# Spreading the last two batches' row sends over every second block, and writing the null rows later

**Profile.** How to read it: one execution, slowest core, us unless ns; L and a number is a source line. 1 busy time by engine, 2 the same in 40 slices (tenths; PEclk the granted TensorE clock), 3 DMA queues, 4 the chain that set the end, 5 groups by cost and what they waited for, 6 DMA issues and landing times.

```text
span 762.7 us, 20471 instructions
## 1 busy us (share of the span) xinstructions
PE 628.5 (82%) x7679; PEld 382.6 (50%) x7679; DVE 575.7 (75%) x1308; ACT 461.6 (61%) x757; POOL 423.5 (56%) x643
## 2 busy tenths in 40 slices
PE   2677989989988888888889888888868999999850
PEld 1433444444544444344434343444424999999850
DVE  2655678778778898898888988898854788666686
ACT  2035576666676656766667676666767566655424
POOL 5025566667566452433736555556685756754663
PEclk8567999999999999999999999999999999999995
DMA  6745645645725518070716253441012223322605
GB/s 195 192 112 106 160 104 131 169 118 109 175 72 119 152 33 202 24 197 4 196 32 173 56 157 71 131 99 55 12 59 54 68 61 89 100 75 65 209 13 166
DMA packets 57549, 82.22 MB, mean 108 GB/s; under 512 B 7672, under 2 KB 48096, under 8 KB 54380
## 3 DMA queue, kind: packets, MB, share of 16 engines
q1 hardware_dynamic: 53132, 72.45, 37.2%
q0 software_dynamic: 4320, 8.47, 3.7%
HBM read 43.55 MB, written 37.17 MB: 106 GB/s over the span
## 4 chain that ended last, share of the span: by engine, by line
PE 44%; DVE 20%; DMA 10%; issue 9%; ACT 8%; POOL 5%; SPq 2%; DVEq 0%; ACTq 0%; POOLq 0%
PE side_ps L1457 8%; PE pair_ps L1606 8%; PE pair_ps L1618 8%; DMA arena<-parts_dram 5%; PE pair_ps L1377 4%; PE pair_ps L1478 4%; ACT probs L745 4%; DVE row_max L916 3%; POOL rows_dram L662 2%; DVE row_max L918 2%; DMA rows_dram<-rows,row_at 2%; DMA arena<-shift_t 2%; DVE rest L939 2%; PE pair_ps L1402 2%; DVE row_max L921 2%
## 5 line engine op out<-in xcount | busy, mean ns | idle before, releaser
L745 ACT ACTIVATE probs<-pair_ps 128x1024 f32<-128x1024 f32 x272 | 275.7, 1021 | 127.2 <-PE pair_ps L1377 125.3
L1457 PE MATMUL side_ps<-probs,v_aug 128*32 128x256 f32 (+3 forms) x2048 | 162.5, 413 | 9.1 <-POOL probs L650 4.0
L1377 PE MATMUL pair_ps<-arena 50*128 50x256 bf16 (+3 forms) x1024 | 107.8, 287 | 26.3 <-DMA arena<-shift_t 7.1
L637 POOL TENSOR_SCALAR_AFFINE_SELECT probs<-probs 128x512 f32<-128x512 f32 x96 | 61.2, 637 | 119.9 <-ACT probs L745 118.9
L871 ACT ACTIVATE arena<-pair_ps,arena 128x128 f32<-128x128 f32 x284 | 81.1, 369 | 63.3 <-PE pair_ps L1606 61.7
L907 DVE TENSOR_REDUCE row_max<-pair_ps 128x4 f32<-128x768 f32 x96 | 89.1, 952 | 27.8 <-PE pair_ps L1411 27.1
L703 POOL DMA_INDIRECT outputs_dram<-arena x71 | 71.4, 1005 | 53.4 <-DVE arena L1262 41.5
L1377 PEld LDWEIGHTS pair_ps<-arena 50*128 50x128 bf16 x1024 | 32.4, 95 | 106.5 <-issue 43.0
L1606 PE MATMUL pair_ps<-arena 128*128 128x128 f32 x568 | 76.8, 279 | 6.6 <-issue 4.2
L916 DVE TENSOR_REDUCE row_max<-pair_ps 128x2 f32<-128x1024 f32 x64 | 76.5, 1219 | 7.6 <-PE pair_ps L1437 7.6
L1457 PEld LDWEIGHTS side_ps<-probs,v_aug 128*32 128x32 f32 x2048 | 47.7, 109 | 62.8 <-issue 35.9
(11 more groups left out here) (177 smaller groups left out, 1045.7 us busy)
## 6 DMA issues: line engine op xcount, KB each, us to landing
arena<-parts_dram SPq DMA_DIRECT2D x96, 192.0 KB
parts_dram<-parts SPq DMA_DIRECT2D x32, 384.0 KB, 3.2
parts_dram<-parts SPq DMA_DIRECT2D x32, 256.0 KB, 2.5
pack<-in_pack SPq DMA_DIRECT2D x8, 578.0 KB, 10.1
arena<-rows_dram SPq DMA_DIRECT2D x71, 65.0 KB, 1.8
parts_dram<-parts SPq DMA_DIRECT2D x32, 128.0 KB, 2.3
arena<-parts_dram SPq DMA_DIRECT2D x32, 128.0 KB
x_t<-in_x_t SPq DMA_DIRECT2D x8, 256.0 KB, 9.4
```

The lines of the kernel that those rows point to most:

```text
L745: nc.scalar.activation(probs[:, n % PROBS, :], pair_ps[RING_AT["score", n][0]][:, :, :].rearrange("p b t -> p (b t)"), ACT.Exp, scale=SCAL ...
L1377: last = nc.tensor.matmul(pair[:, r, col:col + width], k_st[u % STACKS][own, gs, j * P:(j + 1) * P], q_st[u % STACKS][own, gs, q0:q0 + wid ...
L1457: last = nc.tensor.matmul(o_ps[c * VHEAD:(c + 1) * VHEAD, q0:q0 + width], v_aug[u % 2][:, j, first:first + VHEAD], probs[:, slot, r * T + ...
```

**Starting point.**

- time, median of 3 (lowest to highest): 764.26 us (763.23 to 767.6)
- profiled execution, time and span: 764.44 us, 762.7 us
- PE busy: 628.5 us (82%)
- DVE busy: 575.7 us (75%)
- ACT busy: 461.6 us (61%)
- POOL busy: 423.5 us (56%)
- sends of rows (L662), 64: 63.8 us on POOL, mean 997 ns
- sends of results (L703), 71: 71.4 us on POOL, mean 1005 ns

**Reference program.**

```python
x = _layernorm(x + _L0_attn_ref(x, w_qkv, w_out))
...
x_resid = x + o @ w_o
xf = _layer_norm(x_resid, ln2_g, ln2_b).reshape(N, D)
top_w, top_i = jax.lax.top_k(softmax(xf @ w_gate), 2)
for e in range(8):
    gate_e = jnp.sum(jnp.where(top_i == e, top_w / top_w.sum(-1, keepdims=True), 0.0), axis=-1)
    out = out + gate_e[:, None] * (gelu(xf @ w1[e] + b1[e]) @ w2[e] + b2[e])
x = _layernorm(x + out + x_resid)
```

**Change tried.** The eight sends of the batch before the last (`B - 2`) stood ahead of the first block's result; now four stand there, and four behind the results of blocks 0, 2, 4 and 6. The eight sends of the last batch stood behind the results of blocks 20 to 27; now they stand behind blocks 19, 21, and so on to 33. The eight addresses of the null rows were each loaded into a register ahead of their write, one write behind each of the loads of blocks 28 to 35; now all are loaded together, and all eight writes stand behind the load of block 32.

```diff
-         ... "plan": 24, "send": 24, "tails": 28}
+         ... "plan": 24, "send": 23, "tails": 32}
+SEND_EVERY = 2
+SENT_AT_ONCE = 4
...
-            def null_tail(e):
-                end = nc.values_load(segment_end[0:1, e:e + 1], engines=[mybir.EngineType.SP], min_val=e * SEG, max_val=e * SEG + N)
-                sp.dma_start(table[bass.ds(end, BLK), :], null_row[:, :]).then_inc(tails_out, 16)
+            def null_tails():
+
+                reason = "a segment holds at most N rows behind its first"
+                ends = nc.values_load_multi_w_load_instructions(segment_end[0:1, :], engines=[mybir.EngineType.SP], min_val=0,
+                                                                max_val=TABLE_ROWS - BLK, skip_runtime_bounds_check_because=reason)[1]
+                for end in ends:
+                    sp.dma_start(table[bass.ds(end, BLK), :], null_row[:, :]).then_inc(tails_out, 16)
...
-                if CHAIN["tails"] <= n < CHAIN["tails"] + E:
-                    if n == CHAIN["tails"]:
-                        sp.wait_ge(ends_ready, 1)
-                    null_tail(n - CHAIN["tails"])
+                if n == CHAIN["tails"]:
+                    sp.wait_ge(ends_ready, 1)
+                    null_tails()
...
-            for j in range(CHOICES):
+            for j in range(SENT_AT_ONCE):
                 send(B - 2, j)
...
                 send_block(n)
-                if 0 <= n + Y_LAG + 1 - CHAIN["send"] < CHOICES:
-                    send(B - 1, n + Y_LAG + 1 - CHAIN["send"])
+                j, between = divmod(n, SEND_EVERY)
+                if between == 0 and SENT_AT_ONCE + j < CHOICES:
+                    send(B - 2, SENT_AT_ONCE + j)
+                j, between = divmod(n + Y_LAG + 1 - CHAIN["send"], SEND_EVERY)
+                if between == 0 and 0 <= j < CHOICES:
+                    send(B - 1, j)
```

More of the change, by code:

```diff
@@ L105 @@
 CHAIN = {"values": (0, 1), "copy": 1, "turn": 3, "on": 5, "out": 7, "moments": 8, "variances": 10, "root": 11, "apply": 12, "xf": 14,
-         "logits": 16, "copy_rows": 17, "choose": 18, "gap": 20, "rank": 20, "place": 20, "weigh": 22, "plan": 24, "send": 24, "tails": 28}
+         "logits": 16, "copy_rows": 17, "choose": 18, "gap": 20, "rank": 20, "place": 20, "weigh": 22, "plan": 24, "send": 23, "tails": 32}
+SEND_EVERY = 2
+SENT_AT_ONCE = 4
 FINAL_LOAD = {SETTLED - 1 + X_DEPTH + 2 * share: share for share in range(EARLY // 2)}
```

**Outcome.** The kernel needs nearly the same time, 0.4% more.

The changed kernel takes 767.14 us (median of 34 runs) against 763.93 us for the kernel before (median of 34): a ratio of 1.004, 95% interval 1.0025 to 1.0055, or about 3 us. That lies within the range, above its middle, and the interval reaches past the 0.5% that the prediction calls no change.

The account below looks back on a forecast made before the run. The prediction took TensorE to set the pace in the expert stage. It added 0.8 us for block 41 and 0.2 us for the early wait to 764.26 us, giving 765.3 us, between 762.3 and 768.5 us.

Parts of the forecast that it names:

- both waits: Expert stage: TensorE waits for block 41's load, likely 0.8 us; VectorE waits for the batch before's last sends, 0.2 us.
- strongest way to slower: Expert stage: VectorE waits 1.3 us, residual addition costs as much again, block 41 comes 1.7 us late; ends near 768.6 us.
- 0.8 us for block 41: Late expert stage: block 41's load awaits the last batch's last send; TensorE stalls 0.2 to 1.7 us, likely 0.8.
- the early wait: Behind block 6: the batch before's last send lands at 610 to 611 us, VectorE overwrites at 611.28; given 0.2 us.
- the extra send: Behind block 33: the last batch's last send, starting near 662.2 us after the block's own send near 660.9 us.

**Why the prediction was right, and where its sum fell short.**

**The main cause.** The kernel became about 3 us slower (ratio 1.004) mainly because the sends of the last batch's rows end so late that TensorE waits for block 41, the first block whose load needs them all. In the profiled execution it waits 2.07 us for that load: the last send starts at 663.89 us, lands 2.29 us later, the sync queue takes 0.54 us for the block's addresses, and the load 1.88 us. With these sends put back where they stood, and the rest left as changed, TensorE has no such wait and the kernel took 764.80 us against 763.92 us (ratio 1.0019, 0.9992 to 1.0046). With them two blocks later still, the wait is 4.69 us and the time 771.19 us (1.0093, 1.0062 to 1.0124).

**The second cause.** The sends of the batch before end behind block 6 now, and VectorE, about to overwrite those rows in the same buffer, waits 2.49 us. The stage loses only 0.93 us to it in the profiled execution, because this wait takes the place of an older loss. In the kernels with the early sends as before, one VectorE operation of 0.29 us just ahead of the overwriting took 1.87 to 1.89 us and ended 0.1 us after GpSimd had added the residual (1.28 us long). In the changed kernel VectorE stands waiting during that addition, so nothing is stretched: 2.49 us of wait less 1.6 us of stretch leaves 0.9 us. In two other kernels with the same four sends spread VectorE waited only 0.92 and 0.58 us, but then the addition fell on the first of the overwriting operations, which took 1.65 and 1.98 us instead of 0.33 us, and the loss was 0.60 us in both. With these four sends alone put back ahead of the first block, the wait is gone, the stage is level with the kernel before up to block 40, and the time was 766.55 us (ratio 1.0036, 1.0004 to 1.0069).

**What was right.** The prediction said that nothing is gained, since TensorE is full where the sends and null writes lay; it named both waits, the engines that wait and what they wait for, and forecast no change at 765.3 us, range 762.3 to 768.5. The size is another matter: it forecast a rise of 1.0 us and the medians rose by 3.2 us, so the width of the range, and not the sum, kept the time inside. Its strongest way to slower had block 41 come 1.7 us late, near the 1.9 us lost, and the residual addition cost VectorE once more, as it did in the two kernels told above. The null rows' part indeed moves nothing: alone it took 764.45 us, ratio 1.0005 (0.9974 to 1.0036).

**The terms that were too small.** The sum was 0.8 us for block 41 and 0.2 us for the early wait, 1.0 us in all; the trace has 1.9 + 0.9 = 2.8 us.

- For block 41, the prediction let GpSimd send block 33's result 0.7 us after VectorE had finished it, near 660.9 us, and the extra send near 662.2 us. They came at 662.61 and 663.89 us: GpSimd was 2.58 us behind VectorE. About 0.8 us is the distance that it keeps when it has no backlog (0.76 to 0.88 us, blocks 9 to 19), so the prediction put the backlog at nothing, without a reason; the trace of the kernel before already had the same result 3.86 us behind (VectorE done at 660.16, sent at 664.02 us). Spread over every second block, the three sends per two blocks cost 3 x 1.275 = 3.83 us, and TensorE's two blocks 3.79 us, so GpSimd has no slack in the whole stretch and can't make up what is lost: from the start of its first send of rows to that of the last it took 28.41 us instead of 21 x 1.275 = 26.8 us, because five of the sends took 1.14 to 1.39 us and not 0.97 us. The pieces behind the send (2.29, 0.54 and 1.88 us) were as forecast (2.3 to 3.3, 0.5 to 1 and 1.9 us).
- For the early wait, the prediction measured against the moment at which VectorE overwrote the rows before, 611.28 us. But that moment was itself late, by the stretched operation: in the changed kernel VectorE was free at 608.74 us, which is 609.8 us in the times of the kernel before, since the stage began 1.05 us sooner. The last of the four sends started as forecast (606.62 us, or 607.7 us in those times), but took 4.42 us to land (606.62 to 611.04 us), not 2.3 us. In the two other kernels with these sends spread it took 2.84 and 2.50 us.

The Trainium skill, DMA: Bandwidth & Descriptors, section "Anatomy of one DMA — SWDGE (gpsimd) path", puts a software-made DMA at about 2.0 us plus its bytes over 436 GB/s; for 66,560 bytes that is an estimate of 2.15 us. The 2.29 us of the late send agrees roughly, the 4.42 us of the early one doesn't, and the measurement decides.

**What stays open.** The size of block 41's wait differs between executions: 2.07 us in the changed kernel, 0.84 us in the kernel that has only the early sends put back and these late sends untouched. GpSimd's stretch was 27.17 us in that second execution and 28.41 us in the first, which fits 1.2 us of difference. In the changed kernel each of the five long sends began at most 0.12 us behind the start of a VectorE copy or of a VectorE operation on two inputs, and in the other execution the sends fell otherwise; whether the one holds up the other was not tried. Why one early send took 4.42 us to land was not tried either. The times with one group put back (2.6 us above the kernel before with the early sends back, 0.9 us with the late ones back, by medians) are larger than the 0.88 and 0.54 us that the traces show between the first block and the last. With the early sends back the profiled execution spent 1.4 us more behind the last block, for a reason that stays open, and the intervals of the times are too wide to say more.

**What to carry to other kernels.**

Spreading transfers over a stage gives nothing where the engine that sets the pace isn't waiting for them, and it puts off the last one, which is the one somebody waits for: follow each group's last transfer to its reader and count the landing, the address load and the next load behind it. An engine that is given exactly as much work per step as the step lasts has no slack, so take its lateness at the end of the stretch into the sum, not at a single step; the trace before may already show that lateness at the very step in question. A moment read from the trace before is no deadline if it was itself delayed by something that the change will move.

**What the runs showed of the hardware.**

The last send of a group, an indirect DMA of 128 rows, landed 2.29 us, 2.45 us, 2.50 us, 2.84 us and once 4.42 us after its start, while the DMA engines were busy 0.15 to 0.52 of the time.

A VectorE operation of 128x128 elements that takes 0.29 us took 1.87 to 1.89 us beside GpSimd's addition of two 128x512 tiles (1.28 us); it began about 0.5 us ahead of the addition and ended 0.1 us after it, in three traces. In two more an operation of 0.33 us took 1.65 and 1.98 us and again ended 0.1 us after the addition. The Trainium skill, GPSIMD Engine Reference, section "Key points", says that the two engines share their ways into SBUF, and contend where the VectorE instruction runs in a 2-port perf mode or reads two inputs from SBUF. The trace agrees that they contend, and puts the price at 1.6 us for that one operation; which of the two conditions holds here no run shows.

After TensorE had stood 4.69 us waiting for block 41, its granted clock was 0.50 of the full one (1.2 of 2.4 GHz) between 675 and 677 us, and 1.00 from 678 us on. After waits of 2.07 us and 0.84 us at the same place it stayed at 1.00.

Eight addresses were loaded into the sync engine's registers in 0.54 us, as one group.
